# Middle pass of a three-pass kernel: the blur with corner matmuls, first all of f, then all of q, and three turns made by DMA transposes

## The chip, the cores and the metric

The kernel runs on one core of one Trainium2 chip. The metric is the device time of one execution in microseconds; the time before is the median of three runs, 6415.69 us (6414.79 to 6419.18). One more execution of the same kernel was profiled; its own time is 6415.08 us and the span of its trace 6413.3 us.

## The reference

x is (8192, 8, 16, 16) f32. Four layers follow, each of the form x = x + layer(group norm of x), with 4 groups of 2 channels.

```
x = x + L0(_gn(x))      # a tensor-train matrix on all 2048 features, plus a bias
x = x + L1(_gn(x))      # 3x3 convolution 8->8, batch norm over all images, relu
x = x + L2(_gn(x))      # edge-keeping blur, two iterations, then a threshold
x = x + L3(_gn(x))      # as L1 with other weights

# L2: mask = clip(x, 0, 1); twice:
filtered = blur(mask)                       # 7x7 gaussian, each channel alone
local_var = max(blur(mask * mask) - filtered ** 2, 0)
edge_weight = exp(-local_var * 10)
mask = edge_weight * filtered + (1 - edge_weight) * mask
# and at the end mask > 0.5 as 0 or 1
```

A batch norm needs sums over all images, so the work falls into three passes over 64 tiles of 128 images: pass 1 does L0 and the convolution of L1; pass 2 the norm and relu of L1, all of L2, and the convolution of L3; pass 3 the norm and relu of L3. The change touches pass 2 alone.

## The kernel before

The program is one block per pass, each engine with its own instruction list and semaphores between them; the order of the work on each engine is written out by hand in its function slot(t). Slot t works at several tiles at once: in pass 2 the blur of tile t, the residual and norm (x3) of tile t-1, the convolution of tile t-2, and the loads, relu and norm for the tiles t+1 to t+4. slots() runs slots -3 to 65, most of them in a loop of four.

In pass 2 rows hold an image per partition (128 images x 2048 features, 1 MB). The blur needs the transposed form, with image positions on the partitions: 256 positions are two halves h of 128, and per iteration it and channel group cg (4 of 8 channels) there are two output halves o. So a tile has 8 units u = 4*it + 2*cg + o, each of 512 columns (4 channels x 128 images). unit(t, it, cg, o) on TensorE (L888 to L902) makes f = blur(mask) in PSUM bank f_ps[o] from two f32 matmuls of 128x128 weights (one for each input half h), and then q = blur(mask squared) in q_ps[o] in the same way. f and q have one bank for each o.

What the other engines do for a unit: ScalarE fsquare (L989) fsq = f*f, and weigh (L996) weight = exp(-10 var); VectorE in differences (L1103) step = f - mask and var = q - fsq, in weighted (L1116) step = weight * step; GpSimd in update (L850) mask = mask + step after the first iteration, and ScalarE square (L998) the squared mask. After the second iteration threshold (L1128) on VectorE writes over (0 or 1, f16) in the transposed form.

The next steps for a tile before the change: TensorE turns over back to rows (L939, 16 transposes f16, into rows_ps, two banks), VectorE adds it to xs and gives x3 (L1149), takes its norm sums (norm_stats, L1095), GpSimd their root (L839), ScalarE writes x3hat (normalise, L1007), TensorE turns x3hat (L975, 16 transposes f32, into the banks ps), ScalarE copies them to f16 as x3T_hi (L1081) and VectorE writes the rest x3T_lo (L1123), and TensorE convolves them with 3 products of f16 parts (conv, L905). normalise also makes xhat of the next tile, whose transposes (L957) VectorE clips into mask (L1163). The order on TensorE in a slot is: units (0,0,o), conv 0 and 1 of t-2, over of t-1, units (0,1,o), xhat of t+1, units (1,0,o), conv 2 and 3, x3hat of t-1, units (1,1,o).

SP issues every DMA, in order: y load, then a wait for x3, x load, x3 store, a wait for y3, y3 store and statistics (L809 to L826). Pass 1 already turns its rows by DMA: turn_x (L459) in quarters and turn_x1 (L472) in whole rows, with norm_x1 (L664) on VectorE, high_x1 (L596) on ScalarE and low_x1 (L520) on GpSimd making the f16 parts in the row form before the turn.

Of the kernel before, what the change touches and what calls it, by code (L numbers as in the profile page):

```python
# [23 lines left out]
F16 = mybir.dt.float16  # L24
ALU = mybir.AluOpType
ACT = mybir.ActivationFunctionType

P = 128
# [679 lines left out]
def pass_2(nc, tiles, x1_d, y1_d, factor, offset, b_hi, b_lo, c_hi, c_lo, ident, ident16, x3_d, y3_d, stats_d):  # L708
# [9 lines left out]
    with ExitStack() as ctx:  # L718
# [16 lines left out]
        x3hat = sb("p2_x3hat", [P, FEAT])  # L735
# [4 lines left out]
        weight = sb("p2_weight", [P, 4, UNIT])  # L740

        step = sb("p2_step", [P, 8, UNIT])
        over = sb("p2_over", [P, 2, C, P], F16)
        x3T_hi, x3T_lo = sb("p2_x3T_hi", [P, W, P], F16), sb("p2_x3T_lo", [P, W, P], F16)
# [18 lines left out]
        ps = ps[2:] + ps[:2]  # L763
        rows_ps = [bank[:].bitcast(F16) for bank in ps[2:]]
# [18 lines left out]
        tr_over = sem("p2_tr_over")  # L783
        x3_done = sem("p2_x3_done")
        x3hat_done = sem("p2_x3hat_done")
        tr_x3, x3_hi_done, x3_lo_done = sem("p2_tr_x3"), sem("p2_x3_hi"), sem("p2_x3_lo")
# [16 lines left out]

        @block.sync
        def _(sp):
# [3 lines left out]
            def slot(t):  # L809
# [5 lines left out]
                if exists(t - 1, tiles):  # L815
                    sp.wait_ge(x3_done, t.times(2))
                if exists(f, tiles):
                    sp.dma_start(xs[:, f.place(4)], x1_d[f.times(1)]).then_inc(x_in[f.place(4)], 16)
                if exists(t - 1, tiles):
                    sp.dma_start(x3_d[t.times(1, -1)], x3[:]).then_inc(x3_stored, 16)  # L820
                if exists(t - 2, tiles):
# [11 lines left out]
        def _(pool):  # L833
# [5 lines left out]
            def root(t, i):  # L839

                pool.wait_ge(moments[i], t.times(1, 1))
                pool.tensor_tensor(ve[i][:], mv[i][:, :, 1], eps[:], ALU.add).then_inc(vared[i], 1)
# [22 lines left out]

            def slot(t):
                cur, nxt, prv, far = (exists(t + k, tiles) for k in (0, 1, -1, 2))
# [3 lines left out]
                if prv:  # L871
                    root(t - 1, 1)
                if cur:
                    update(t, 1)
                if exists(g, tiles):
                    add_relu(g, 0)
                if far:
                    root(f, 0)
                if exists(g, tiles):
                    add_relu(g, 1).then_inc(x2_done, 1)  # L880
# [4 lines left out]
        def _(pe):  # L885
            pe.wait_ge(blur_in, 16)

            def unit(t, it, cg, o):  # L888
                u = 4 * it + 2 * cg + o

                need(pe, fsq_done, t.times(8, u - 1))
                need(pe, diff_done, t.times(8, u - 1))
                pe.wait_ge(mask_done if it else mask_in, t.times(4, 2 * cg + 2))
                for h in range(2):
                    last = nc.tensor.matmul(f_ps[o][:], blur[:, h, P * o:P * o + P], flat(part(mask, t.place(2), cg, h)),  # L895
                                            start=(h == 0), stop=(h == 1))
# [460 lines left out]
```

## Time and profile before

| | us |
|---|---|
| median of three runs | 6415.69 |
| the profiled execution's own time | 6415.08 |
| span of its trace | 6413.3 |
| TensorE busy | 5739.4 (89%) |
| VectorE busy | 3475.8 (54%) |
| ScalarE busy | 2651.7 (41%) |
| GpSimd busy | 2027.6 (32%) |
| mean busy share of the DMA engines over the span, queue 1 | 40.6% |

Pass 1 ends before 3300 us, pass 2 does its blur from 3352 to 5863 us, and pass 3 fills the rest from about 5960 us on. The first stretch of rows 1 below is pass 2's blur, the second one slot of it. A record's duration holds the latency of its pipeline, so records of one engine overlap; the distance from one start to the next is what an instruction costs a busy engine. An f32 matmul shows as two records, each with its own weight load.

### The profile page before, as it was taken

The page shows a single profiled execution, that of the slowest core. Times are in us where ns is not written, and L with a number is a line of the kernel's source. Part 1 is how long each engine was busy: PE and PEld are TensorE (multiplying, and loading weights), DVE is VectorE, ACT ScalarE, POOL GpSimd, SP SyncE. Part 2 cuts the span into 40 slices and gives each one's busy share as a digit, 9 for nine tenths or more (in the row PEclk, how much of TensorE's full clock was granted, in tenths as well). Part 3 has the DMA queues.
Part 4 walks back from the last instruction along what each step waited for, and adds up shares of the span by engine and source line. Part 5 has one row for each costly group of instructions (what it writes and reads, how often), then busy time and mean ns, then how long its engine had stood idle before and what let it go on. Part 6 is the DMA issues. An engine that isn't in the chain of part 4 may idle for free. (4 is left out here: it accounts for less than half of the span.)

```text
span 6413.3 us, 85204 instructions
## 1 busy us (share of the span) xinstructions
PE 5739.4 (89%) x28328; PEld 3036.1 (47%) x28328; DVE 3475.8 (54%) x6477; ACT 2651.7 (41%) x4163; POOL 2027.6 (32%) x2127
## 2 busy tenths in 40 slices
PE   7999999999999999999949999999999999997000
PEld 4454445444544445444525555555555555554000
DVE  5333333333333333333338888888888888886333
ACT  3111111111111111111127777777777777763777
POOL 2333333333433333333313333333333333331000
PEclk9999999999999999999979999999999999998555
DMA  2444434443443344434432333223333333321999
GB/s 55 100 111 120 100 99 108 119 104 99 106 119 106 99 104 118 109 100 103 112 109 93 112 107 111 106 106 106 106 106 106 106 109 110 110 86 70 420 425 405
DMA packets 662433, 817.47 MB, mean 127 GB/s; under 512 B 575496, under 2 KB 579848, under 8 KB 580104
## 3 DMA queue, kind: packets, MB, share of 16 engines
q1 hardware_dynamic: 662160, 813.78, 40.6%
q8 instruction: 177, 2.90, 0.2%
q14 instruction: 96, 0.79, 0.0%
HBM read 340.74 MB, written 338.69 MB: 106 GB/s over the span
## 5 line engine op out<-in xcount | busy, mean ns | idle before, releaser
L566 PE MATMUL p_tt<-tt_hi,p_xT_hi 128*128 128x512 f16 x4096 | 1553.1, 379 | 24.4 <-DMA p_xT_lo<-p_x_lo 19.6
L566 PE MATMUL p_tt<-tt_lo,p_xT_hi 128*128 128x512 f16 x4096 | 1552.9, 379 | 0.0
L566 PE MATMUL p_tt<-tt_hi,p_xT_lo 128*128 128x512 f16 x4096 | 1552.9, 379 | 0.0
L655 DVE SCALAR_TENSOR_TENSOR p_x<-p_tt,p_x 128x512 f32<-128x512 f32 x256 | 177.0, 692 | 1520.7 <-PE p_tt L566 1520.7
L895 PE MATMUL p_f<-p_mask,p_blur 128*128 128x512 f32 x2048 | 966.6, 594 | 0.9 <-ACT p_fsq L989 0.9
L901 PE MATMUL p_q<-p_sq,p_blur 128*128 128x512 f32 x2048 | 962.5, 592 | 1.0 <-ACT p_sq L1005 1.0
L599 ACT ACTIVATE p_x_hi<-p_hat 128x512 f16<-128x512 f32 x256 | 161.1, 629 | 1938.2 <-DVE p_hat L673 1927.2
L857 POOL TENSOR_TENSOR p_mask<-p_mask,p_step 128x512 f32<-128x512 f32 x256 | 326.8, 1277 | 1352.0 <-DVE p_step L1121 1350.2
L566 PEld LDWEIGHTS p_tt<-tt_hi,p_xT_hi 128*128 128x128 f16 x4096 | 400.9, 98 | 506.8 <-DMA p_xT_lo<-p_x_lo 19.9
L566 PEld LDWEIGHTS p_tt<-tt_hi,p_xT_lo 128*128 128x128 f16 x4096 | 400.9, 98 | 483.7 <-issue 0.7
L566 PEld LDWEIGHTS p_tt<-tt_lo,p_xT_hi 128*128 128x128 f16 x4096 | 400.9, 98 | 475.0 <-issue 0.6
L901 PEld LDWEIGHTS p_q<-p_sq,p_blur 128*128 128x128 f32 x2048 | 389.0, 190 | 491.1 <-issue 472.6
L528 POOL TENSOR_TENSOR p_x_var<-p_x_mv,p_eps 128x1 f32<-128x1 f32 x256 | 106.0, 414 | 1529.2 <-DVE p_x_mv L662 1529.2
L895 PEld LDWEIGHTS p_f<-p_mask,p_blur 128*128 128x128 f32 x2048 | 374.7, 190 | 400.4 <-issue 398.6
L610 ACT ACTIVATE p_x_hi<-p_hat 128x512 f16<-128x512 f32 x256 | 147.1, 621 | 702.7 <-DVE p_hat L646 702.7
L1121 DVE SCALAR_TENSOR_TENSOR p_step<-p_weight,p_step 128x512 f32<-128x512 f32 x512 | 339.5, 683 | 179.9 <-ACT p_weight L996 179.3
L989 ACT ACTIVATE p_fsq<-p_f 128x512 f32<-128x512 f32 x512 | 304.0, 594 | 310.2 <-PE p_f L895 310.2
L1243 ACT ACTIVATE p_relu<-p_y,offset,factor 128x256 f32<-128x256 f32 x512 | 370.2, 806 | 143.7 <-DMA p_y<-y_rows 143.7
L1016 ACT ACTIVATE p_relu<-p_y,offset,factor 128x256 f32<-128x256 f32 x512 | 391.7, 828 | 60.3 <-DMA p_y<-y_rows 55.4
L585 PE MATMUL p_cv<-conv_hi,p_x1T_hi 128*128 128x256 f16 (+2 forms) x1408 | 376.0, 279 | 19.2 <-ACT p_y L619 12.3
L585 PE MATMUL p_cv<-conv_lo,p_x1T_hi 128*128 128x256 f16 (+2 forms) x1408 | 385.2, 278 | 0.0
L585 PE MATMUL p_cv<-conv_hi,p_x1T_lo 128*128 128x256 f16 (+2 forms) x1408 | 375.2, 278 | 0.0
(119 smaller groups left out, 8946.1 us busy)
## 6 DMA issues: line engine op xcount, KB each, us to landing
x_rows<-p_x SPq DMA_DIRECT2D x128, 1024.0 KB, 6.2
y_rows<-p_y SPq DMA_DIRECT2D x128, 1024.0 KB, 4.1
p_y<-y_rows SPq DMA_DIRECT2D x128, 1024.0 KB, 7.0
p_x<-x_rows SPq DMA_DIRECT2D x128, 1024.0 KB, 7.4
p_x<-in_x_dram SPq DMA_DIRECT2D x64, 1024.0 KB, 8.5
out_dram<-p_relu SPq DMA_DIRECT2D x64, 1024.0 KB, 9.1
p_xT_hi<-p_x_hi SPq DMA_TRANSPOSE x256, 2.4
p_xT_lo<-p_x_lo SPq DMA_TRANSPOSE x256, 2.5
```

The source lines that it names most:

```text
L566: last = nc.tensor.matmul(tt_ps[n % 2][:], a[:, k, :], group(b[:, k, :], n), start=(k == 0 and i == 0), stop=(k == BLOCKS - 1 and i == 2))
L585: last = nc.tensor.matmul(cv_ps[n % 2][:, o:o + P * (j1 - j0)], a[:, w_in, :], b[:, P * j0:P * j1], start=(i == 0 and v == 0), stop=(i == ...
L599: act.activation(part_of(x1_hi, g), hat[:, (g + 1) % 2, :].rearrange("p (w k) -> p w k", w=W), ACT.Copy).then_inc(x1_hi_done, 1)
L610: act.activation(group(x_hi, g), hat[:, g % 2, :], ACT.Copy).then_inc(x_hi_done, 1)
L655: dve.scalar_tensor_tensor(group(x1[:], g).rearrange("p (n k) -> p n k", k=W), tt_ps[g % 2][:].rearrange("p (k n) -> p n k", k=W), 1.0 / T ...
L857: pool.tensor_tensor(m, m, step[:, u, :], ALU.add).then_inc(mask_done, 1)
L895: last = nc.tensor.matmul(f_ps[o][:], blur[:, h, P * o:P * o + P], flat(part(mask, t.place(2), cg, h)), start=(h == 0), stop=(h == 1))
L901: last = nc.tensor.matmul(q_ps[o][:], blur[:, h, P * o:P * o + P], flat(part(sq, it, cg, h)), start=(h == 0), stop=(h == 1))
L989: act.activation(fsq[:, u % 4, :], f_ps[o][:], ACT.Square).then_inc(fsq_done, 1)
L1016: return act.activation(relu[:, HW * c:HW * c + HW].rearrange("b (h w) -> b h w", w=W), ys[:, t.place(2), :, H * c:H * c + H].rearrange("b ...
L1121: dve.scalar_tensor_tensor(step[:, u, :], weight[:, u % 4, :], 1.0, step[:, u, :], ALU.min, ALU.mult).then_inc(step_done, 1)
L1243: last = act.activation(relu[:, t.place(4), HW * c:HW * c + HW].rearrange("b (h w) -> b h w", w=W), ys[:, t.place(4), :, H * c:H * c + H]. ...
```

## The change

blur_pair(t, it, cg) takes the place of two units. It issues all of f for both output halves, then all of q. For each output half one full 128x128 matmul with the input half of the same number stays; the product with the other input half becomes a matmul with a 64x64 corner of the blur matrix (the rest of that block is zero), placed by tile_position at rows 0-63, columns 64-127, or at rows 64-127, columns 0-63. Its 512 columns stay. Which instruction raises f_done and q_done follows.

over and x3's f16 parts are turned by DMA transposes on SP's queue. over_rows goes to GpSimd, which adds it to xs (add_over) in place of VectorE. x3hat comes from VectorE (norm_x3) in place of ScalarE, x3_hi from ScalarE (high_x3) and x3_lo from GpSimd (low_x3), all in row form. exp writes var in place. differences is split in change and variance. The order on each engine is new: xhat is made two tiles ahead; in VectorE's list the norm sums of t+2 come first and those of t-1 sit between change and variance of pair (0,1).

```diff
@@ sync, slot(t), exists(t - 1)
+                    sp.wait_ge(over_done, t.times(2))
+                    for o in range(2):
+                        sp.dma_start_transpose(out=over_rows[:, :, o, :], in_=flat(over[:, o])).then_inc(over_in, 16)
                     sp.wait_ge(x3_done, t.times(2))
...
                     sp.dma_start(x3_d[t.times(1, -1)], x3[:]).then_inc(x3_stored, 16)
+                    sp.wait_ge(x3_lo_done, t.times(4))
+                    need(sp, conv_done, t.times(4, -4))
+                    for out, rows in ((x3T_hi, x3_hi), (x3T_lo, x3_lo)):
+                        sp.dma_start_transpose(out=out[:], in_=rows[:].rearrange("p w k -> p (w k)")).then_inc(x3T_in, 16)
@@ gpsimd
+            def add_over(t):
+                pool.wait_ge(over_in, t.times(32, 32))
+                need(pool, x3_stored, t.times(16))
+                need(pool, x3hat_done, t.times(4))
+                for j in range(2):
+                    at = slice(FEAT // 2 * j, FEAT // 2 * j + FEAT // 2)
+                    pool.tensor_tensor(x3[:, at], over_rows[:]...[:, at], xs[:, t.place(4), at], ALU.add).then_inc(x3_done, 1)
+            def low_x3(t, g):
+                pool.wait_ge(x3_hi_done, t.times(4, g + 1))
+                need(pool, x3T_in, t.times(32))
+                pool.tensor_tensor(part_of(x3_lo, g), part_of(x3hat, g), part_of(x3_hi, g), ALU.subtract).then_inc(x3_lo_done, 1)
+            # slot: update(t,0); add_over(t-1); root(t-1,1); update(t,1); root(t+2,0); low_x3(t-1,0..3); add_relu(t+3,0); add_relu(t+3,1)
@@ tensor
+            def blur_pair(t, it, cg):
...
+                for o in range(2):
+                    need(pe, fsq_done, t.times(8, u + o - 1))
+                    need(pe, diff_done, t.times(8, u + o - 1))
+                    nc.tensor.matmul(f_ps[o][:], blur[:, o, P * o:P * o + P], m[o], start=True, stop=False, skip_group_check=True)
+                nc.tensor.matmul(f_ps[0][low], blur[top, 1, P // 2:P], m[1][top], start=False, stop=True,
+                                 tile_position=(0, P // 2), skip_group_check=True).then_inc(f_done, 1)
+                nc.tensor.matmul(f_ps[1][top], blur[low, 0, P:P + P // 2], m[0][low], start=False, stop=True,
+                                 tile_position=(P // 2, 0), skip_group_check=True).then_inc(f_done, 1)
+                pe.wait_ge(sq_done[it], t.times(2, cg + 1))
+                # then the same four for q, from the squares s into q_ps, after var_done
+            # slot: pair 00; conv 0,1 (t-2); pair 01; xhat of t+1; pair 10; conv 2,3; pair 11
-                        for k in range(8):
-                            last = nc.tensor.transpose(rows_ps[j][:, P * k:P * k + P], over[:, k % 2, CG * j + k // 2, :], ident16)
-                        for k in range(4):
-                            last = nc.tensor.transpose(ps[j][:, P * k:P * k + P], blocks_of(x3hat[:])[:, :, 4 * j + k], ident)
@@ scalar, the new slot (calls in order; relu of t+3, y3 of t-2)
+            # fsquare 000, 001; weigh 000, 001; copy_y3 0, 1; relu 0, 1, 2; fsquare 010, 011; square(t,1,0); relu 3;
+            # weigh 010, 011; relu 4..7; fsquare 100, 101; high_x3(t-1); weigh 100, 101; square(t,1,1); square(t+1,0,0);
+            # copy_y3 2, 3; normalise(t+2); fsquare 110, 111; square(t+1,0,1); weigh 110, 111
-                    normalise(t - 1, 1, x3hat[:], x3[:], x3hat_done)
-                        act.activation(x3T_hi[:, 4 * j:4 * j + 4, :], ps[j][:]..., ACT.Copy).then_inc(x3_hi_done, 1)
+                    act.activation(part_of(x3_hi, g), part_of(x3hat, g), ACT.Copy).then_inc(x3_hi_done, 1)
@@ vector, the new slot (calls in order, pairs for both o)
+            # change 00; variance 00; weighted 00; norm_stats(t+2, 0); change 01; norm_stats(t-1, 1), after x3_done; variance 01;
+            # clip 0 (t+1); weighted 01; clip 1, 2, 3; norm_x3(t-1); change 10; variance 10; weighted 10; threshold(t,0);
+            # 8 bn_stats of y3 (t-2); change 11; variance 11; weighted 11; threshold(t,1)
-                        dve.tensor_tensor(x3[:, 1024 * j:1024 * j + 1024], rows_ps[j], ...
-                dve.tensor_tensor(x3T_lo[:, 4 * j:4 * j + 4, :], ps[j][:]..., x3T_hi[:, 4 * j:4 * j + 4, :], ALU.subtract).then_inc(x3_lo_done, 1)
+                    dve.tensor_scalar(part_of(x3hat, g), group(x3[:], g).rearrange("p (k w) -> p w k", w=W), mv[1][:, g, 0:1],
+                                      rstd[1][:, g:g + 1], ALU.subtract, ALU.mult).then_inc(x3hat_done, 1)
```

## Rows read from the trace of the kernel before

**Rows 1.** Stretches: us; busy PE, PEld, DVE, ACT, POOL; PEclk, DMA share, GB/s.

```profile
3351.90:5865.00 2513.10, 2509.63 (x11218) 1401.72 (x11218) 2047.55 (x3923) 1772.37 (x2775) 807.94 (x884) 1.00 0.30 104
...
4521.75:4561.25 39.50, 39.50 (x180) 22.14 (x179) 32.28 (x63) 28.09 (x44) 12.79 (x14) 1.00 0.31 107
```

**Rows 2.** Timeline of TensorE in that slot: start, us, instructions merged.

```profile
4528.62 0.27 PE L918 MATMUL p_b<-conv_hi,p_x3T_hi 128*128 128x256 f16 x1
...
4532.38 1.06 PE L939 MATMUL p_a<-ident,p_over 128*128 128x128 f16 x16
4533.28 1.94 PE L895 MATMUL p_f<-p_mask,p_blur 128*128 128x512 f32 x4
...
4540.20 1.04 PE L957 MATMUL p_b<-ident,p_xhat 128*128 128x128 f32 x8
...
4541.95 1.88 PE L895 MATMUL p_f<-p_mask,p_blur 128*128 128x512 f32 x4
...
4552.58 1.06 PE L975 MATMUL p_b<-ident,p_x3hat 128*128 128x128 f32 x8
...
4554.38 1.88 PE L895 MATMUL p_f<-p_mask,p_blur 128*128 128x512 f32 x4
```

**Rows 3.** The same of VectorE, with idle time and releaser.

```profile
4531.07 0.69 DVE L1121 SCALAR_TENSOR_TENSOR p_step<-p_weight,p_step 128x512 f32<-128x512 f32 x1 [1.06 <-ACT p_weight L996]
...
4534.34 2.35 DVE L1149 TENSOR_TENSOR p_x<-p_a,p_x 128x1024 f32<-128x1024 f16 x2
...
4537.80 2.46 DVE L1097 BATCH_NORM_STATS2 p_st<-p_x 128x6 f32<-128x512 f32 x4
4540.33 0.38 DVE L1100 BATCH_NORM_AGGREGATE p_mv<-p_st 128x2 f32<-128x6 f32 x4
...
4543.60 1.28 DVE L1163 TENSOR_SCALAR p_mask<-p_a 128x512 f32<-128x512 f32 x2
```

**Rows 4.** The same of GpSimd, then of ScalarE.

```profile
4531.84 1.27 POOL L857 TENSOR_TENSOR p_mask<-p_mask,p_step 128x512 f32<-128x512 f32 x1 [18.25 <-DVE p_step L1121]
...
4546.78 2.37 POOL L864 TENSOR_TENSOR p_x<-p_x,p_relu 128x1024 f32<-128x1024 f32 x1
4549.10 0.21 POOL L842 TENSOR_TENSOR p_ve<-p_mv,p_eps 128x4 f32<-128x4 f32 x1
...
4527.60 2.92 ACT L1011 ACTIVATE p_xhat<-p_x,p_shift,p_rstd 128x512 f32<-128x512 f32 x4
...
4553.27 1.05 ACT L1005 ACTIVATE p_sq<-p_mask 128x1024 f32<-128x1024 f32 x1
4554.22 0.59 ACT L989 ACTIVATE p_fsq<-p_f 128x512 f32<-128x512 f32 x1
```

**Rows 5.** Pass 1's rows parts by tile: duration ns min/median/max; then one on the timeline.

```profile
L673 DVE TENSOR_SCALAR p_hat<-p_x,p_x_mv,p_x_rstd x256: 710/717/1642, 108.0 to 3246.9; 128x512 f32<-128x512 f32 x128
...
3000.20 1.63 DVE L673 TENSOR_SCALAR p_hat<-p_x,p_x_mv,p_x_rstd 128x512 f32<-128x512 f32 x1 [0.72 <-POOL p_x_rstd L530]
...
3000.22 1.16 POOL L523 TENSOR_TENSOR p_x_lo<-p_hat,p_x_hi 128x512 f16<-128x512 f32 x1
```

**Rows 6.** SP's timeline in pass 1 (start, us of issue); then DMA us to landing.

```profile
3001.22 0.36 SPq L487 DMA_DIRECT2D p_x<-in_x_dram  x1
3005.10 3.60 SPq L478 DMA_TRANSPOSE p_x1T_hi<-p_x_hi  x1
3008.75 2.00 SPq L478 DMA_TRANSPOSE p_x1T_lo<-p_x_lo  x1
...
p_x1T_lo<-p_x_lo SPq DMA_TRANSPOSE x64, 4.4
```

**Rows 7.** The page's groups: busy us, mean ns of one, idle before.

```profile
L895 PEld LDWEIGHTS p_f<-p_mask,p_blur 128*128 128x128 f32 x2048 | 374.7, 190 | 400.4 <-issue 398.6
```

**Rows 8.** End of pass 2 by stretch, columns as in rows 1.

```profile
5874.00:5878.40 4.40, 0.20 (x2) 0.00 (x0) 0.30 (x4) 2.27 (x4) 1.51 (x4) 1.00 0.16 67
5878.40:5884.00 5.60, 4.28 (x19) 3.71 (x20) 3.96 (x11) 4.00 (x7) 0.00 (x0) 0.50 0.48 192
```

More of the change, by code:

```diff
@@ L874, in slot @@
                     update(t, 1)
+                if far:
+                    root(f, 0)
+                if prv:
+                    for k in range(GROUPS):
+                        low_x3(t - 1, k)
                 if exists(g, tiles):
                     add_relu(g, 0)
-                if far:
-                    root(f, 0)
-                if exists(g, tiles):
                     add_relu(g, 1).then_inc(x2_done, 1)
@@ L1141, in slot @@
                 if cur:
-                    differences(t, 0, 0, 1)
+                    change(t, 0, 0, 0)
+                    change(t, 0, 0, 1)
+                    variance(t, 0, 0, 0)
+                    variance(t, 0, 0, 1)
                     weighted(t, 0, 0, 0)
                     weighted(t, 0, 0, 1)
-                if prv:
-                    need(dve, x3_stored, t.times(16, -16))
-                    for j in range(2):
-                        dve.wait_ge(tr_over, t.times(2, j - 1))
-                        dve.tensor_tensor(x3[:, 1024 * j:1024 * j + 1024], rows_ps[j],
-                                          xs[:, (t - 1).place(4), 1024 * j:1024 * j + 1024], ALU.add).then_inc(x3_done, 1)
+                if far:
+                    dve.wait_ge(x2_done, f.times(1, 1))
+                    norm_stats(f, 0, xs[:, f.place(4)])
                 if cur:
-                    differences(t, 0, 1, 0)
+                    change(t, 0, 1, 0)
+                    change(t, 0, 1, 1)
                 if prv:
@@ L1164, in slot @@
                                           ALU.max, ALU.min).then_inc(mask_in, 1)
-                if cur:
-                    weighted(t, 0, 1, 1)
-                if far:
-                    dve.wait_ge(x2_done, f.times(1, 1))
-                    norm_stats(f, 0, xs[:, f.place(4)])
-                if cur:
-                    differences(t, 1, 0, 0)
+                        if j == 0 and cur:
+                            weighted(t, 0, 1, 0)
+                            weighted(t, 0, 1, 1)
+                elif cur:
+                    weighted(t, 0, 1, 0)
+                    weighted(t, 0, 1, 1)
+                if prv:
+                    norm_x3(t - 1)
+                if cur:
+                    change(t, 1, 0, 0)
+                    change(t, 1, 0, 1)
+                    variance(t, 1, 0, 0)
+                    variance(t, 1, 0, 1)
+                    weighted(t, 1, 0, 0)
+                    weighted(t, 1, 0, 1)
+                    threshold(t, 0)
                 if old:
@@ L1178, in slot @@
                 if cur:
-                    differences(t, 1, 0, 1)
-                if cur:
-                    differences(t, 1, 1, 0)
-                    weighted(t, 1, 0, 0)
-                    weighted(t, 1, 0, 1)
-                    threshold(t, 0)
-                    differences(t, 1, 1, 1)
-                if prv:
-                    for j in range(4):
-                        x3_low(t - 1, j)
-                if cur:
+                    change(t, 1, 1, 0)
+                    change(t, 1, 1, 1)
+                    variance(t, 1, 1, 0)
+                    variance(t, 1, 1, 1)
                     weighted(t, 1, 1, 0)
                     weighted(t, 1, 1, 1)
-                if nxt:
-                    differences(t + 1, 0, 0, 0)
-                if cur:
                     threshold(t, 1)
```

194 lines of the change are left out of this document (95 added, 99 removed).

## The prediction

> **What bounds the kernel now.** I read the page's slices first: TensorE is full in all of passes 1 and 2. The change touches pass 2 alone, so the stretches by engine come next. In pass 2's blur TensorE works 2509.6 of 2513.1 us at a granted clock of 1.00, with the other engines far below [rows 1]. In one slot it has no gap in 39.50 us, while VectorE is busy 32.28, ScalarE 28.09, GpSimd 12.79 [rows 1]. So a slot costs TensorE's own sum, and every us taken off it is a gain until another engine, or a chain through several, ends later. VectorE leaves only 7.2 us of room, and that is the question of this change.
>
> **TensorE's sum.** Two units take 6.92 us on the timeline (xhat's turn starts at 4540.20, the pair's first f at 4533.28), less 0.05 for the slower first one: 6.87 for 8 f32 matmuls of 512 columns, 0.86 each. Two convolution banks take 3.76 (4528.62 to 4532.38), over's turn 0.90 (to 4533.28), xhat's 1.75 (4540.20 to 4541.95), x3hat's 1.80 (4552.58 to 4554.38) [rows 2]. Check: 4 x 6.87 + 2 x 3.76 + 0.90 + 1.75 + 1.80 = 39.45.
> The two turns go: minus 2.70, leaving 36.8. Of the 32 f32 matmuls 16 stay full and 16 become 64x64 corners of the same 512 columns. A phase (f or q of a pair) is two full ones and two corners. One after the other a phase costs 4 x 0.86 = 3.43, as now; wholly side by side 3 x 0.86 = 2.57. Each f32 matmul is two records; if the instructions start in order, the second record of the first corner can run beside the first of the second corner, and no more: three half steps of 0.43 for the two corners, 3.0 a phase. No row of the trace has two matmuls in different parts of the array, so both ends stay open: the slot's TensorE sum is 29.9, 33.3 or 36.7. I take the middle.
> The Trainium skill speaks both for and against: TensorEngine Tiling (Array Packing), Tiling Modes, Key Properties, says that different tiles run in parallel, and also that a change of the tiling mode drains the engine, which here happens twice a phase. No run yet shows either; by the first alone the sum would be 29.9, and the second is what the slower rival below prices.
>
> **The other engines.** VectorE loses the x3 add (2.35 for two) and four x3_low (0.60 each; two of the like form take 1.28, the last 0.68) [rows 3], and gains four norm_x3. The same form in pass 1 takes 0.71 at the median and up to 1.64; the long ones lie beside GpSimd's subtraction (start 3000.20 against 3000.22, 1.16 long) [rows 5]. Here low_x3 of group g comes just when norm_x3 of g+1 or g+2 runs, so I take 0.85 each, ends 0.63 and 1.6: 3.4. VectorE: 32.3 - 2.35 - 2.4 + 3.4 = 30.9. ScalarE loses x3hat (like xhat, 2.9 [rows 4]) and four f16 copies and gains four: 25. GpSimd gains two adds of 1024 columns at 2.32 (4546.78 to 4549.10) [rows 4] and four subtractions of 1.16 [rows 5]: 12.8 + 4.6 + 4.6 = 22. None reaches 39.5, and VectorE is above TensorE only if the corners overlap wholly. So loads alone would give 31 to 37 us a slot.
>
> **The chain.** Engines take their work in order, and the moved steps make one chain through all of them. I walk a slot from S, where TensorE starts pair 00, with middle phases of 3.0 us.
> q of pair 00 ends at 6.0. VectorE takes 0.60 for each variance, ScalarE's exp follows, both weighted are done by 8.5. GpSimd's two updates of 1.25 [rows 4] end at 10.5.
> over's last threshold ends at about S + 4.2. Its two transposes go on SP's queue behind the y load, issued about at S. In pass 1 two transposes of twice the size are issued 3.9 us after such a load; the first starts at 3005.10, and the second, issued at 3008.75, lands 4.4 later: 8.05 in all [rows 6]. Half of that is 4, all of it 8; I take 5.5 to 6, so over is back in rows at S + 10, hidden behind the updates. (If all of it is paid, 12.2, 1.7 us later than what covers it.)
> add_over: 2 x 2.32, to 15.2. VectorE reaches the norm sums of t-1 earlier, at 14.5, and waits. They take 2.54 + 0.38 [rows 3]: 18.2. Then VectorE runs without a gap: two variances 1.2, four clips and two weighted 3.6, four norm_x3 3.4, two change and two variance 2.4: 28.8. This is what the new order puts in a row: variance 01 and change 10, which TensorE's banks wait for, stand behind x3's sums and norm.
> ScalarE can make exp 10 only now (b: 29.4), and behind it in its list stand square 11, square 00 of t+1 (0.95 each, 4553.27 to 4554.22), two y3 copies (1.0), xhat of t+2 (2.85) and only then fsquare 110 (0.59 with its latency, 0.5 taken) [rows 4]: 35.8. f of pair 11 has been ready since about 30.5. change 110 on VectorE adds 0.65: 36.5, and then the first f of the next slot may write bank f_ps[0]. Hops between engines cost 0.08 where a row shows one (4531.07 + 0.69 against 4531.84) [rows 3, 4]; some of the ten are in my sums, so I add 0.3: 36.8 us a slot.
> TensorE enters the chain only by q of pair 00: with full overlap 5.15 in place of 6.0 gives 36.0; with none 6.9 gives 37.7, where TensorE's own 36.7 is about the same. So the slot is 36.0 to 37.7 whatever the corners do, and TensorE gets a gap of about 3.5 us ahead of each slot in the middle case.
> Late transposes of x3 are hidden: x3_lo ends near 29.5, both land by 38, and the convolution that reads them starts at S + 6 of the next slot (42.8).
>
> **The sum.** There are 64 slots with a blur: (39.5 - 36.8) x 64 = 173 less. The tail after the last blur has nothing to hide behind and gets longer: over's turn 0.9 becomes about 4.5, the add 2.35 becomes 4.7, x3hat's turn with its f16 parts (about 3.3) becomes two 16-block transposes of 8 plus 1.5 for the parts; together 12 more. 6415.1 - 173 + 12 = 6254, against the profiled execution's 6415.1, which lies 0.6 below the median; I don't correct for that.
>
> **Rivals.**
> (a) Corners that cost more than full matmuls: slower. The place is each change between full and corner matmuls. In the trace weight loads are hidden beside matmuls; if a change of the array's shape keeps a load from running ahead, a phase pays up to four exposed pairs of load and drain. A weight load of an f32 record takes 0.19 [rows 7]; four of them exposed are 0.8 a phase and give 36.7 + 6.4 = 43.1 a slot, 6415 + 3.6 x 64 + 12 = 6657. It decides above 39.5, that is from 0.35 a phase over serial corners. For it: no row shows such a matmul. Against it: over's 16 transposes, each with a load of its own, take 0.90, 0.06 each, so loads do run ahead where the shape stays [rows 2].
> (b) The clock. After a gap TensorE's granted clock had fallen from 1.00 to 0.50, and the 5.6 us behind it ran at 0.50 [rows 8]. That gap held 0.20 us of work in 4.4 us, and mine is 3.5 without any. If mine lowers it too, pair 00 takes 9 in place of 6 and all of the chain comes 3 later: 39.8 a slot, 6446, about no gain. The Trainium skill (TensorE: Matmul & The Clock Gate, What's actually happening) says that the throttled state is the default and activity releases it; by that rule, the trace agrees with 0.50 after its gap, a longer wait would cost clock as well as time, and this rival gains.
> (c) A shorter chain: over lands and norm_x3 runs sooner than I take, or ScalarE reaches fsquare 110 early, and the slot comes near VectorE's 30.9 plus the gaps that it can't lose (some 3 us): 34, 6415 - 352 + 12 = 6075. Against it: the stretch from x3's sums to fsquare 110 is 20 us in which nearly every step is back to back.
> (d) The transposes come late, at S + 12.2 or later: 38.5 to 39, 6350 to 6395. For it: they share one queue with 1 MB loads.
>
> **How the numbers follow.** Forecast 0.58, with its own range 6203 (36.0 a slot) to 6312 (37.7); (a) 0.10, (b) 0.06, (c) 0.17, (d) 0.09. The range takes in (c) and the forecast and the near part of (d): 6065 to 6345. Within 0.2% (13 us), about what a measurement of this kernel tells from no change, lies only a part of (a), (b) and (d): 0.03. Faster is the rest of the forecast, (c) and (d): 0.84. Slower: 0.13.
>
> **What would show it.** Right: TensorE busy about 33 us of a slot of 36 to 37, with one gap of 3 us ahead of f of pair 00, ended by VectorE's change; VectorE busy 85%, a wait of under 1 us for x3 from GpSimd; clock 1.00; the tail longer. Wrong: corner records that start one after the other or with gaps (the sum of a phase is read at once); VectorE waiting for x3 for 2 us or more (d); a PEclk under 1 in the slices of pass 2 (b); a slot under 35 (c). The blur over 2513 us long would make the forecast wrong in sign.

## The result: 90 us slower, where 162 us less was forecast

The changed kernel takes 6505.95 us (median of four, 6505.23 to 6509.16) against 6416.29 for the kernel before in the same series; the ratio is 1.014 (95% interval 1.0123 to 1.0158). The forecast was 6254, with a range of 6065 to 6345. Its sign was wrong. A time below is the median over all executions of a run; one execution of e2 (12483.93 us) and one of e10 (23387.74 us) were far slower than their fellows, and the ratios leave them out.

The extra time is in pass 2. From the first f to the last q the blur takes 2589.5 us (3350.06 to 5939.60) against 2513.1 [rows 1]: 76 more. From there to the last matmul of the convolution it takes 42.2 us against 26.7: 15 more, where 12 was forecast. The blur begins 1.8 us earlier. 76.4 + 15.5 - 1.8 = 90.

Stretches of the changed kernel, columns as in [rows 1]: the steady part, one slot (from f of pair 00 to the next f of pair 00), its last 5.6 us, and then the f phase of pair 00 and what follows it:

```profile
3700.00:5800.00 2100.00, 1796.61 (x7497) 762.67 (x7496) 1800.23 (x3074) 1334.46 (x2048) 1286.60 (x1022) 0.92 0.51 141
4476.70:4517.44 40.74, 34.67 (x146) 14.87 (x147) 35.34 (x62) 26.10 (x40) 25.17 (x20) 0.92 0.52 145
4511.80:4517.44 5.64, 0.09 (x2) 0.03 (x1) 5.64 (x11) 3.69 (x6) 4.50 (x2) 0.82 1.10 221
4517.44:4522.65 5.21, 5.21 (x9) 1.44 (x9) 4.15 (x7) 1.23 (x2) 0.00 (x0) 0.54 0.99 368
4522.65:4535.00 12.35, 12.35 (x59) 5.42 (x57) 7.97 (x17) 8.36 (x13) 7.10 (x4) 1.00 0.23 43
```

The slot went from 39.50 to 40.74 us although TensorE has less to do. It does nothing for 5.6 us, and the f phase behind the gap runs at a granted clock of 0.54 and takes 5.21 us. TensorE's timeline shows the gap and what ended it, and a later phase at full clock:

```profile
4517.44 3.75 PE L935 MATMUL p_f<-p_mask,p_blur 128*128 128x512 f32 x4 [5.55 <-DVE p_step L1122]
...
4532.22 1.98 PE L943 MATMUL p_q<-p_sq,p_blur 128*128 128x512 f32 x4
4534.13 0.64 PE L944 MATMUL p_q<-p_sq,p_blur 64*64 64x512 f32 x1
4534.14 0.64 PE L946 MATMUL p_q<-p_sq,p_blur 64*64 64x512 f32 x1
4534.61 0.59 PE L944 MATMUL p_q<-p_sq,p_blur 64*64 64x512 f32 x1
4534.62 0.59 PE L946 MATMUL p_q<-p_sq,p_blur 64*64 64x512 f32 x1
```

The two corners start 0.01 us apart, record by record: they overlap wholly. The phase still takes 2.92 us (4532.22 to 4535.14, where xhat's turn starts), 0.35 more than three full matmuls at 0.86. Of the 0.35, 0.20 lies ahead of the first corner (1.91 us from the phase's start, where two full matmuls are 1.71) and 0.15 from there to the next matmul (1.01 against 0.86).

VectorE's list ended the gap. Its timeline in the last part of the slot, GpSimd's beside it, and ScalarE's:

```profile
4542.57 3.02 DVE L1145 TENSOR_SCALAR p_x3hat<-p_x,p_mv,p_rstd 128x512 f32<-128x512 f32 x4
4545.51 1.27 DVE L1122 SCALAR_TENSOR_TENSOR p_step<-p_f,p_mask 128x512 f32<-128x512 f32 x2
4546.71 1.27 DVE L1132 SCALAR_TENSOR_TENSOR p_var<-p_q,p_fsq 128x512 f32<-128x512 f32 x2
4548.08 2.43 DVE L1139 SCALAR_TENSOR_TENSOR p_step<-p_var,p_step 128x512 f32<-128x512 f32 x2
4550.43 4.39 DVE L1154 SCALAR_TENSOR_TENSOR p_over<-p_mask,p_step 128x512 f16<-128x512 f32 x2
4554.75 2.70 DVE L1205 BATCH_NORM_STATS2 p_y_st<-p_y 128x6 f32<-128x256 f32 x8
4557.37 1.27 DVE L1122 SCALAR_TENSOR_TENSOR p_step<-p_f,p_mask 128x512 f32<-128x512 f32 x2
...
4561.15 1.29 DVE L1154 SCALAR_TENSOR_TENSOR p_over<-p_mask,p_step 128x512 f16<-128x512 f32 x2
...
4546.14 5.38 POOL L898 TENSOR_TENSOR p_x_lo<-p_x3hat,p_x_hi 128x512 f16<-128x512 f32 x4
4551.48 5.56 POOL L884 TENSOR_TENSOR p_x<-p_x,p_relu 128x1024 f32<-128x1024 f32 x2
...
4554.22 1.07 ACT L1006 ACTIVATE p_fsq<-p_f 128x512 f32<-128x512 f32 x2
```

Two instructions of line 1154 (threshold) take 4.39 us while GpSimd adds, and 1.29 us ten microseconds later, when GpSimd is idle; two of line 1139 (weighted) take 2.43 against 1.29. Line 1132 (variance, at 4546.71), which reads one operand from PSUM, keeps its 1.27 beside the first of GpSimd's low_x3. The two instructions of threshold one by one (duration ns min/median/max), against 0.68 for such a one in the kernel before:

```profile
L1154 DVE SCALAR_TENSOR_TENSOR p_over<-p_mask,p_step x2: 1636/2235/2834, 4550.4 to 4552.0; 128x512 f16<-128x512 f32 x2
```

The Trainium skill names a cause (GPSIMD Engine Reference, 1. Specifications): GpSimd's SBUF interfaces are shared with VectorE, and VectorE's instructions with two SBUF inputs contend. The trace agrees: of VectorE's instructions in this slot only such ones are long, with the 2.83 us above; the runs without the neighbour are below.

ScalarE had finished fsquare 110, which change 110 waits for, by 4554.8 and the second one by 4555.3; VectorE got to change 110 at 4557.37.

### The profile page after: what moved, and what is told of

Same layout as the page of the kernel before. It is cut to its first block and busy times, and to the rows that moved or that the text cites. A ratio compares the mean times of both kernels' runs of the same rounds, so it can differ in the third digit from the quotient of the medians.

```text
span 6503.6 us, 81638 instructions
## 1 busy us (share of the span) xinstructions
PE 5447.1 (84%) x26280; PEld 2567.5 (39%) x26280; DVE 3649.0 (56%) x6349; ACT 2521.2 (39%) x3907; POOL 2813.4 (43%) x2511
## 5 line engine op out<-in xcount | busy, mean ns | idle before, releaser
L935 PE MATMUL p_f<-p_mask,p_blur 128*128 128x512 f32 x1024 | 602.2, 718 | 349.4 <-DVE p_step L1122 346.8
L877 POOL TENSOR_TENSOR p_mask<-p_mask,p_step 128x512 f32<-128x512 f32 x256 | 368.7, 1460 | 790.8 <-DVE p_step L1139 790.6
L1012 ACT ACTIVATE p_var<-p_var 128x512 f32<-128x512 f32 x512 | 314.8, 632 | 658.2 <-DVE p_var L1132 658.2
L943 PE MATMUL p_q<-p_sq,p_blur 128*128 128x512 f32 x1024 | 508.9, 620 | 22.3 <-ACT p_sq L1021 19.1
L935 PEld LDWEIGHTS p_f<-p_mask,p_blur 128*128 128x128 f32 x1024 | 204.4, 222 | 569.3 <-issue 566.0
L1139 DVE SCALAR_TENSOR_TENSOR p_step<-p_var,p_step 128x512 f32<-128x512 f32 x512 | 404.5, 831 | 19.3
L1111 DVE BATCH_NORM_STATS2 p_st<-p_x 128x6 f32<-128x512 f32 x512 | 316.1, 681 | 80.3 <-POOL p_x L892 56.6
```

What stands on the lines that cost most here:

```text
L877: pool.tensor_tensor(m, m, step[:, u, :], ALU.add).then_inc(mask_done, 1)
L935: nc.tensor.matmul(f_ps[o][:], blur[:, o, P * o:P * o + P], m[o], start=True, stop=False, skip_group_check=True)
L943: nc.tensor.matmul(q_ps[o][:], blur[:, o, P * o:P * o + P], s[o], start=True, stop=False, skip_group_check=True)
L1012: act.activation(var[:, u % 4, :], var[:, u % 4, :], ACT.Exp, scale=-10.0).then_inc(weight_done, 1)
L1111: dve.bn_stats(st[i][:, g, :], group(source, g))
L1139: dve.scalar_tensor_tensor(step[:, u, :], var[:, u % 4, :], 1.0, step[:, u, :], ALU.min, ALU.mult).then_inc(step_done, 1)
```

## Experiments

Times are medians; ratios are to the kernel before in the same series (medians 6416.5 to 6417.7).

**Does TensorE's work matter? (e1_full_blocks)** The changed kernel, each corner a full block again (f shown, q likewise):

```diff
-                nc.tensor.matmul(f_ps[0][low], blur[top, 1, P // 2:P], m[1][top], ..., tile_position=(0, P // 2)).then_inc(f_done, 1)
-                nc.tensor.matmul(f_ps[1][top], blur[low, 0, P:P + P // 2], m[0][low], ..., tile_position=(P // 2, 0)).then_inc(f_done, 1)
+                for o in range(2):
+                    nc.tensor.matmul(f_ps[o][:], blur[:, 1 - o, P * o:P * o + P], m[1 - o], ...).then_inc(f_done, 1)
```

> The changed kernel with each 64x64 corner matmul replaced by the full 128x128 block, so TensorE gets 1.0 us more work in a pair-phase couple. Theory A (the slot is set by the chain over VectorE and GpSimd, and the 5.5 us gap ahead of each slot halves the clock for f of pair 00): the gap shrinks to about 3, the clock stays at 1.00, q of pair 00 ends 6.9 us after the slot's start in place of 8.1, the slot goes from 40.75 to 39.5 and the time falls to about 6425, although TensorE works more. Theory B (the slot is set by TensorE and by its changes of shape): 4 us more a slot without the shape changes' 0.35 a phase back, so 1 to 3 us more a slot, 6570 to 6700.

Measured: 6504.72, ratio 1.0133 (1.0116 to 1.015), the same as with corners; neither number that was expected (6425, or 6570 and more) came. TensorE's gap shrank to 2.1 us and the slot stayed. So TensorE's sum does not set the slot, and the corners are worth nothing in this order. The clock still falls behind the shorter gap, as two stretches show (the gap, and the pair behind it, columns as above), and so the f phase behind it takes 5.21 us (4521.80 to 4527.01), as long as with corners:

```profile
4519.67:4521.80 2.13, 0.00 (x0) 0.03 (x1) 2.13 (x7) 0.14 (x1) 0.99 (x1) 1.00 1.22 282
4521.80:4529.70 7.90, 7.90 (x15) 3.44 (x16) 5.53 (x9) 2.42 (x4) 0.00 (x0) 0.78 0.96 297
...
4521.80 3.52 PE L935 MATMUL p_f<-p_mask,p_blur 128*128 128x512 f32 x4 [2.13 <-DVE p_step L1120]
4525.12 2.06 PE L937 MATMUL p_f<-p_mask,p_blur 128*128 128x512 f32 x4
4527.01 1.88 PE L942 MATMUL p_q<-p_sq,p_blur 128*128 128x512 f32 x4
```

What the corners save in that phase, the lower clock behind the longer gap takes back. Of the 52 such phases between 3700 and 5800 us, 9 ran at full clock (3.5 us), and the slots behind those take 39.1 to 39.2 (41.8 to 42.0 once in four slots), near the 39.5 that was expected with the clock at 1.00.

**The clock alone (e2_warm_gap).** Filler work in the gap, whose result nothing uses:

```diff
                     blur_pair(t, 1, 1)
+                if cur and old and nxt:
+                    for _ in range(20):
+                        nc.tensor.matmul(ps[0][:, 0:3 * P], c_lo[:, 0:P], c_hi[:, 0:3 * P], start=True, stop=True)
```

> The changed kernel with 20 f16 matmuls of 384 columns (0.16 us each, 3.2 us, into a bank that is free there) behind pair 11 of each full slot, in the gap; their result is not used. Theory A: they keep the clock at 1.00, f of pair 00 takes 2.9 us and not 5.2, and the slot falls by 2.3 to 38.4: about 6356. Theory B (the low clock hides under something else that ends later): no change, 6500 to 6510. If the remaining gap of 2 us still lowers the clock: no change either, and PEclk in the slices stays 9.

Measured: 6448.7, ratio 1.0048 (1.0032 to 1.0064): 57 us back, where 150 were expected if the clock stayed up and none if it fell. 2.1 to 2.2 us of the gap stayed in every slot, and the clock did both. Two neighbouring slots, TensorE's timeline and the f phase as a stretch:

```profile
4498.05 1.96 PE L935 MATMUL p_f<-p_mask,p_blur 128*128 128x512 f32 x4 [2.19 <-DVE p_step L1125]
...
4536.48 2.38 PE L935 MATMUL p_f<-p_mask,p_blur 128*128 128x512 f32 x4 [2.21 <-DVE p_step L1125]
...
4498.05:4500.94 2.89, 2.89 (x9) 0.84 (x9) 2.79 (x5) 1.23 (x2) 0.00 (x0) 1.00 0.99 352
4536.48:4540.69 4.21, 4.21 (x9) 0.94 (x9) 4.11 (x7) 1.23 (x2) 0.00 (x0) 0.67 0.97 350
```

Between 3700 and 5800 us 24 of the 52 phases took 2.9 us and 28 took 4.2 to 4.6. A slot behind a phase at full clock takes 38.4 us, the 38.4 that was expected; behind a slow one it takes 40.1, and one slot in four takes 41.5 to 42.1 whatever its clock. So the clock is worth 2.3 us of the changed kernel's slot (40.7), and by itself it does not bring the kernel to the one before. What decides between the two clocks behind the same gap is open.

**ScalarE's order (e3_fsquare_first).** fsquare of pair 11 ahead of normalise(t+2):

```diff
-                if exists(t + 2, tiles):
-                    normalise(t + 2)
                 if cur:
                     fsquare(t, 1, 1, 0)
                     fsquare(t, 1, 1, 1)
+                if exists(t + 2, tiles):
+                    normalise(t + 2)
```

> The changed kernel with ScalarE's fsquare of pair 11 ahead of xhat of t+2 (2.9 us earlier). As the prediction's walk had it, ScalarE ends the gap: 2.9 us less a slot and 6320 or less. Theory A now (VectorE, slowed beside GpSimd in threshold(t,0), 4.39 us in place of 1.28, ends it): fsquare is ready early for nothing, the time stays within 10 us of 6506.

Measured: 6508.64, ratio 1.0143 (1.0126 to 1.016): no change, as theory A had it, and TensorE's wait for line 1122 is 287 us as before. The last link is not ScalarE, where the prediction had put it, but VectorE.

**GpSimd's additions away from threshold (e5_adds_early).** The sum of x and relu moves to the head of the slot, for tile t+2, behind a wait for over:

```diff
+                if far:
+                    if prv:
+                        pool.wait_ge(over_done, t.times(2))
+                    add_relu(f, 0)
+                    add_relu(f, 1).then_inc(x2_done, 1)
                 if cur:
                     update(t, 0)
...
-                if exists(g, tiles):
-                    add_relu(g, 0)
-                    add_relu(g, 1).then_inc(x2_done, 1)
```

> The changed kernel with GpSimd's two adds of relu moved from the slot's end to its start (for tile t+2, behind a wait for threshold(t-1,1)), where GpSimd idles 11 us. Theory A: threshold(t,0) has only low_x3's tail beside it and falls from 4.4 to about 2 us, change of pair 11 comes 2.1 earlier, the gap is near 3.4: 38.6 a slot, 6370, and 6220 if the clock stays up. Theory B (GpSimd does not slow VectorE): threshold stays at 4.4, time within 10 us of 6506 or later because weighted 00 waits.

Measured: 6362.19, ratio 0.9912 (0.9895 to 0.9928), where 6370 was expected: 144 us back from one move on an engine that is 62% busy. It changes the place of the sum too, so the next two runs take contention by itself.

**Contention alone, and both terms (e12_no_adds, e13_no_adds_warm).** Nothing is moved; both kernels leave out the sum of x and relu but for 8 columns of each 1024, and the second has the filler matmuls of e2 as well:

```diff
-                return pool.tensor_tensor(x, x, relu[:, FEAT // 2 * half:FEAT // 2 * half + FEAT // 2], ALU.add)
+                return pool.tensor_tensor(x[:, 0:8], x[:, 0:8], relu[:, FEAT // 2 * half:FEAT // 2 * half + 8], ALU.add)
```

> The changed kernel with GpSimd's addition of x and relu (two instructions over 128x1024, 5.6 us a slot at its end) cut to 8 columns each, so that most of that sum is left out; nothing is moved. Contention theory: threshold of channels 0, now 4.39 us for two beside that addition, comes down to 1.3 to 2.0; weighted of the third pair stays near 2.4 (it runs beside the low parts of x3 on GpSimd). VectorE reaches the change of the last pair 2.4 to 3.0 us earlier, ScalarE's square (2.1 us ahead of it now) takes over: gap before f of pair 00 from 5.55 to 3.0 to 3.4 us, slot 38.2 to 38.7, time 6506 - 64 x (2.0 to 2.5) = 6346 to 6378. Rival (the slot is set by the way through the norm sums and exp, the slowed VectorE only fills its wait): slot stays above 40, 6470 or more.

Measured: 6346.81, ratio 0.989 (0.9874 to 0.9907), 159 us less than the changed kernel. Threshold and weighted by line (busy us, mean ns), first in the changed kernel, then in this one:

```profile
L1139 DVE SCALAR_TENSOR_TENSOR p_step<-p_var,p_step 128x512 f32<-128x512 f32 x412 | 324.4, 828 | 15.5
L1154 DVE SCALAR_TENSOR_TENSOR p_over<-p_mask,p_step 128x512 f16<-128x512 f32 x206 | 291.2, 1454 | 0.0
```

```profile
L1139 DVE SCALAR_TENSOR_TENSOR p_step<-p_var,p_step 128x512 f32<-128x512 f32 x436 | 342.8, 827 | 16.2
L1154 DVE SCALAR_TENSOR_TENSOR p_over<-p_mask,p_step 128x512 f16<-128x512 f32 x220 | 192.3, 914 | 0.0
```

and VectorE's threshold(t,0) and TensorE's gap in one slot:

```profile
4513.39 2.25 DVE L1154 SCALAR_TENSOR_TENSOR p_over<-p_mask,p_step 128x512 f16<-128x512 f32 x2
...
4518.99 3.56 PE L935 MATMUL p_f<-p_mask,p_blur 128*128 128x512 f32 x4 [3.41 <-DVE p_step L1122]
```

Threshold fell from 1454 to 914 ns; two of them still take 2.25 beside low_x3, a little over the 2.0 expected. Weighted stayed, and the gap came down to 3.41 us, as expected. The clock still falls: 53 of 55 f phases behind a gap took 4.2 us or more, most of them 4.5. In the steady part of the changed kernel no engine waits for the sum that is left out here, so what its absence gives back is VectorE's time beside it.

> As the run without the addition, and 20 filler matmuls of TensorE behind q of the last pair, in its gap (their result is used by nothing). Theory that both terms missing in the sum are contention and clock: with both taken away the slot comes to the 36.8 of the prediction plus 0.35 for each of its phases on the chain (f of pair 00, q of 00 and f of 01: about 1), 37 to 38, time 6270 to 6330. Rival (a third term is missing): slot 38.2 or more, 6346 or more, though the clock reads 0.98 or more in f of pair 00.

Measured: 6275.02, ratio 0.978 (0.9764 to 0.9796), inside the 6270 to 6330 expected: another 72 us. From 3700 to 5600 us the granted clock is 1.00. Successive norm sums of y3 on VectorE give the slots:

```profile
4407.04 2.70 DVE L1208 BATCH_NORM_STATS2 p_y_st<-p_y 128x6 f32<-128x256 f32 x8
4443.31 2.69 DVE L1208 BATCH_NORM_STATS2 p_y_st<-p_y 128x6 f32<-128x256 f32 x8
4480.25 2.70 DVE L1208 BATCH_NORM_STATS2 p_y_st<-p_y 128x6 f32<-128x256 f32 x8
4519.94 2.70 DVE L1208 BATCH_NORM_STATS2 p_y_st<-p_y 128x6 f32<-128x256 f32 x8
4556.32 2.70 DVE L1208 BATCH_NORM_STATS2 p_y_st<-p_y 128x6 f32<-128x256 f32 x8
...
4491.45 1.29 DVE L1128 SCALAR_TENSOR_TENSOR p_step<-p_f,p_mask 128x512 f32<-128x512 f32 x2 [3.53 <-issue]
```

36.3, 36.9, 39.7 and 36.4 us: three slots of four are at the 36.8 of the prediction (the last line is VectorE's timeline at the head of the long one). In the fourth VectorE stands idle for 3.53 us ahead of change 00 and the trace shows nothing that it waited for. It comes once in four slots, and the loop has four slots; that it is the loop's jump is likely, not shown. The Trainium skill (Runtime: NRT & Kernel Launch, Instruction fetch mechanics) says that a taken branch to code outside the sequencer's window stalls for a fetch; one such stall in a loop of four slots would look like this, and no run here tells it from another cause. In the changed kernel one slot in four takes 41.7 against 40.7.

**The pair form on the kernel before (e9_corners_alone).** Turns on TensorE, and the old order of VectorE and ScalarE:

```diff
-                    unit(t, 0, 0, 0)
-                    unit(t, 0, 0, 1)
+                    blur_pair(t, 0, 0)
```

> The kernel before with the pair-wise blur and its corners alone; the turns stay on TensorE, VectorE's and ScalarE's lists stay. TensorE's sum is 4 x 5.85 + 7.5 + 0.9 + 1.75 + 1.8 = 35.4 us a slot. Theory A (the turns and their new order are the half that costs): 36 to 37.5 a slot, 6210 to 6310, faster than before. Theory B (the corner matmuls cost the time): slower than before.

Measured: 6630.89, ratio 1.0333 (1.0315 to 1.035), where 6210 to 6310 was expected. TensorE waits inside the f phase:

```profile
4516.03 1.10 PE L898 MATMUL p_f<-p_mask,p_blur 128*128 128x512 f32 x2 [1.63 <-DVE p_step L1114]
4529.12 1.10 PE L898 MATMUL p_f<-p_mask,p_blur 128*128 128x512 f32 x2 [1.54 <-DVE p_step L1111]
4538.02 1.10 PE L898 MATMUL p_f<-p_mask,p_blur 128*128 128x512 f32 x2 [2.82 <-DVE p_step L1111]
```

The second output half's f needs the bank that change(o=1) frees, and in the old list that stands behind the variance of o=0, whose q now ends with the pair, and behind what the list has in between (norm sums, or weighted and threshold). The corner phases themselves are as short as above (4518.06 to 4520.98 for q of the first), so it is not the corner matmuls that cost the time: the gain in TensorE's sum (4 us a slot) is turned into waits.

**An order cut to the pairs, turns still on TensorE (e10_corners_order, e11_order_full).** The calls on VectorE, in short; the edit goes pair by pair, and not over both pairs at once as the expectation puts it, and ScalarE's list is changed to match:

```diff
+                    # change 00; variance 00; weighted 00; norm_stats(t+2); x3 add (t-1); change 01; norm_stats(t-1); variance 01;
+                    # weighted, clips; change 10; variance 10; weighted 10; threshold(t,0); y3 sums; x3_low; pair 11 likewise
```

> The kernel before with the pair form of the blur (corners of f, then corners of q, both pairs' halves apart) and, on VectorE and ScalarE, an order cut to it: differences and steps of both pairs of a slot (change a, change b), then both variances, then the weighted products, then the norm sums of two slots later. The turns stay on TensorE, the sums stay where they were on GpSimd. Theory (the pair form alone lost 213 us because change of the second pair sat behind work on VectorE that waits for the first pair's q): with the order mended TensorE's waits inside the f phase go, its sum of 35.4 us a slot and VectorE's 32.3 set the pace, slot 35.5 to 36.5, time 6417 - 64 x (3 to 4) = 6160 to 6230. Rival (a phase of corners ends later for its results than a full one, whatever the order): slot at or above 39.5, 6417 or more. Second rival (the order helps, and the chain through GpSimd then sets the slot as in the short-chain runs): slot 37 to 38, 6260 to 6320.

> The same order as the run with corners, but each blur matmul over the full 128x128 block. TensorE's sum is then that of the kernel before, 39.45 us a slot. If TensorE sets the slot in both: 6417 within 15, and the difference to the run with corners is the worth of the corners, about 4 us a slot, 200 to 250 us. If the chain sets the slot in both (second rival), this run stands within 30 us of the one with corners or the order loses here: 6430 or more.

Measured: 6696.79 (ratio 1.0436, 1.0415 to 1.0457) and 6795.67 (1.059, 1.0572 to 1.0608): both forecasts missed (6160 to 6230, and 6417). The times lie where the rivals had them, above 6417 and above 6430, but not for the first rival's reason, since the full blocks lose more than the corners. The waits inside the f phase are gone. With corners TensorE waits 3.9 us a slot for ScalarE's copies of y3, which stand behind two exp that wait for VectorE's variances, and 1.3 us for ScalarE's x3hat, and VectorE for fsquare. TensorE's timeline with corners:

```profile
4511.85 1.17 PE L979 MATMUL p_b<-ident,p_x3hat 128*128 128x128 f32 x8 [1.33 <-ACT p_x3hat L1014]
4516.87 1.97 PE L979 MATMUL p_a<-ident,p_x3hat 128*128 128x128 f32 x8 [3.85 <-ACT p_y L1025]
```

My order made a longer chain of its own. What the two runs show together is only that in one fixed order the corners can be worth 99 us.

**A shorter chain (e6_short_chain, e7_stats_last, e8_short_chain_full).** To the early additions: xhat of t+1 made early on ScalarE, fsquare 11 right behind the square of pair 11, and on VectorE change 11 ahead of threshold(t,0):

```diff
                     weighted(t, 1, 0, 0)
                     weighted(t, 1, 0, 1)
+                    change(t, 1, 1, 0)
+                    change(t, 1, 1, 1)
                     threshold(t, 0)
+                    variance(t, 1, 1, 0)
+                    variance(t, 1, 1, 1)
```

> The adds early as in e5, and three moves that keep long work out of the stretch between x3's norm and the next slot's first f: xhat of t+1 made right behind fsquare 00, fsquare of pair 11 right behind square 11, change of pair 11 ahead of threshold(t,0). All of the change's arithmetic stays. Theory A: x3_done comes about 17.8 us after the slot's start and the next slot can begin 17.5 later: 35.3 us a slot, 6417 - 3.9 x 64 + 12 = about 6180, PEclk at 1.00 for most of it. Theory B (the DMA transposes or the corner matmuls themselves cost the time): the order does nothing beyond e5, 6340 to 6370.

> e6 with y3's eight bn_stats behind threshold(t,1) in place of ahead of weighted 11. over is ready 2.7 us earlier, but VectorE's own list at the slot's start is as long: theory A says within 0.5 us a slot of e6 (32 us), and earlier only if the turn of over was late in e6. If over's turn is what x3 waits for: 1.5 to 2.5 us a slot less than e6, 6020 to 6090.

> e6 with full 128x128 blocks in place of the corners. Now the chain is short, TensorE's own sum of 36.7 us should be the slot: 6417 - 2.5 x 64 + 12 = about 6270, 90 above e6. If the chain still sets the slot as in e1, it equals e6.

Measured: 6296.01 (0.981, 0.9794 to 0.9827), 6298.27 (0.9815) with the sums of y3 behind threshold(t,1), and 6302.43 (0.9819, 0.9803 to 0.9835) with full blocks. The first is between its two theories (6180, and 6340 to 6370); the other two came as the chain theory had them, near the first, and the 6 us between corners and full blocks are inside the intervals. The gap ahead of pair 00 is gone. A wait ahead of q of pair 10 has come in its place (TensorE), while VectorE stands idle for x3 with q of pair 01 long ready:

```profile
4521.06 3.75 PE L944 MATMUL p_q<-p_sq,p_blur 128*128 128x512 f32 x4 [3.18 <-DVE p_var L1133]
...
4517.04 2.47 DVE L1112 BATCH_NORM_STATS2 p_st<-p_x 128x6 f32<-128x512 f32 x4 [2.30 <-POOL p_x L892]
...
4520.22 1.29 DVE L1133 SCALAR_TENSOR_TENSOR p_var<-p_q,p_fsq 128x512 f32<-128x512 f32 x2 [0.26 <-issue]
```

**The variances in that idle time (e14_variance_first, e15_variance_full).**

```diff
+                    variance(t, 0, 1, 0)
+                    variance(t, 0, 1, 1)
                 if prv:
                     dve.wait_ge(x3_done, t.times(2))
                     norm_stats(t - 1, 1, x3[:])
-                if cur:
-                    variance(t, 0, 1, 0)
-                    variance(t, 0, 1, 1)
```

> The short-chain run with one more move: on VectorE the variances of pair 01 stand ahead of the norm sums of x3, in the 2.3 us in which it waited for x3. TensorE's wait for them before q of pair 10 (142 us in the steady part, 2.6 to 3.2 each) goes, and with it the low clock behind it (q of 10 took 3.75 there against 1.96). If the way through TensorE set the slot: 1.0 to 2.5 us less a slot, 6296 - 64 x (1.0 to 2.5) = 6136 to 6232. Rival (the way through x3, exp and the updates of the mask sets it, and VectorE only swaps its work): 6296 within 15.

> The same order with each blur matmul over the full 128x128 block (4 us more of TensorE a slot). If TensorE is now near the bound, the corners are worth 30 to 150 us (about 0.5 to 2.3 us a slot): this run that much above the one with corners. If the chain still sets the slot: within 15 of it.

Measured: 6235.02 (0.9717, 0.9704 to 0.973) with corners, 3 us above its expected range, and 6267.23 (0.9764, 0.9751 to 0.9777) with full blocks, as expected. One slot of the first, then 3700 to 5600 us of the first and of the second:

```profile
4502.85:4538.50 35.65, 32.88 (x148) 14.25 (x146) 33.91 (x61) 25.88 (x41) 24.52 (x20) 1.00 0.59 163
...
3700.00:5600.00 1900.00, 1745.17 (x7627) 761.33 (x7627) 1748.19 (x3136) 1340.86 (x2081) 1266.56 (x1040) 0.98 0.59 158
...
3700.00:5600.00 1900.00, 1900.00 (x7546) 1005.30 (x7545) 1753.94 (x3095) 1366.78 (x2064) 1257.14 (x1032) 1.00 0.58 157
```

With corners it is 182 us faster than the kernel before and 271 faster than the changed one, with the changed kernel's operations and only their order changed (the additions, xhat, fsquare 11, change and variance 11, variance 01). In the slot shown the clock reads 1.00, and VectorE is the fullest engine with 33.9 of 35.65 us; over the long stretch the clock is 0.98, and TensorE waits about 2 us a slot (110 us in all) for VectorE's clips of the mask. With full blocks TensorE has no gap in 1900 us and a slot is 36.8, which is the 39.45 less the two turns of the prediction: there TensorE's own sum is the bound. The corners are worth 32 us here, 0.5 a slot of the 4 that they take off TensorE, since the chain takes over below; in the same place they were worth about 6 in the short-chain order and nothing in the changed kernel.

## Why the prediction was wrong, step by step

- **TensorE's sum: right, and without weight.** 33.3 us was taken, 32.9 is what the last run shows at full clock. That it came out so is luck, two errors that cancel: the corners overlap wholly (2.57 a phase was the bound for that), and 0.35 a phase is lost at the changes between full and corner matmuls. Both clauses of the Trainium skill's tiling rule (TensorEngine Tiling (Array Packing), Tiling Modes, Key Properties) that the prediction cited fit: the tiles run in parallel, and the changes of shape cost. Rival (a) was right in kind; it needed 0.35 a phase over serial corners (3.43), and with full overlap the phase is 2.92.
- **VectorE at 30.9 us: the step that failed.** It is 35.3 in the profiled slot. norm_x3 was sized well (3.0 against 3.4), and so was the rest; 4.2 of the 4.4 us more are weighted 10 (2.43 in place of 1.29) and threshold(t,0) (4.39 in place of 1.29), which read both operands from SBUF while GpSimd works. The rows of pass 1 had shown a slowdown of this kind (0.71 alone, 1.63 beside a GpSimd subtraction) [rows 5], there on an instruction with one tensor input, and I priced it for the new instructions alone, not for those that were there already and now lie beside a GpSimd with twice its work (25.2 us a slot; 22 was forecast, 12.8 before).
- **VectorE's list was not walked to its end.** The chain left VectorE at S + 28.8 and came back to it at 35.8 for change 110, by way of ScalarE. Between stand weighted 10, threshold(t,0) and the sums of y3, behind exp 10 at 29.4; at 1.2, 1.2 and 2.6 they end at 34.4, a margin of 1.4 us that was never written down. Contention took 4.2 (1.14 and 3.10). Against the trace, with S = 4517.44: fsquare 110 ends at 37.4, 1.6 late, less than the clock below costs; change 110 frees the bank at 40.7 in place of 36.5.
- **The clock, rival (b), given 0.06: it happened.** The phase behind the gap took 5.21 us against 2.92 at full clock, 2.3 more, of the 3 that the rival priced, and everything behind it in the chain is 2.2 to 2.7 later (x3 added at 17.5 against 15.2). It was named a rival when its own gap of 3.5 us was part of the forecast; it belonged into the sum (behind gaps of 3.4 us in e12 the phase was slow in nearly every slot). Alone it would have made 36.8 + 2.3 = 39.1 a slot, still a small gain. The Trainium skill's rule that the throttled state is the default and activity releases it (TensorE: Matmul & The Clock Gate, What's actually happening), which the prediction weighed, would have put the clock in the sum; the 0.54 behind the gap agrees with it.
- **The sum of the two.** 40.74 less 2.3 (clock) less 2.5 (VectorE's 4557.37 behind ScalarE's first fsquare of the pair, done by 4554.9) is 35.9, and the run with both taken away has 36.3 to 36.9 in three slots of four. By times: 6506 - 159 (contention) - 72 (clock) = 6275, and the 21 above 6254 are less than the 3 us that one slot in four loses there (16 x 3 = 48).
- **The turns: right.** over's two transposes were issued at 4521.85 and were back in time; VectorE waited 0.73 us for x3. Rival (d) did not occur (its own 38.5 a slot gives 6363, not 6350, and so lay outside the stated range). The longer tail came as forecast, 15 against 12.
- **Rival (c), 34 a slot:** not in this order, but its direction was: with five moves the same operations take 35.65 in most slots.

## What to carry to other kernels

When work moves to GpSimd, price again every VectorE instruction with two SBUF operands that will lie beside it, not only the new ones, and walk each engine's list through to the instruction that ends the chain, with the margin written down. If the sum has a gap on TensorE, the lowered clock behind it is a term of the sum, with both of its values, since the same gap gave either. Work saved on the engine that was the bound is worth its price only until the chain takes over: the same corners gave 0, about 6, 32 and 99 us in four orders, so mend the order first and then measure the saving.

## What the runs showed of the hardware

- VectorE's scalar_tensor_tensor over 128x512 f32 with both operands in SBUF took 0.68 us alone and 1.64 and 2.83 beside GpSimd's tensor_tensor; with one operand in PSUM it did not change (1.27 for two). GpSimd was slowed too: its sum over 128x1024 had a mean of 2.80 us, and 2.36 in the kernel before. Beside norm_x3 (tensor_scalar, 4542.57 to 4545.59), which itself stayed short, GpSimd's small instructions of the root took 0.56, 0.68 and 1.50 us, and 0.20, 0.20 and 1.01 five us earlier.
- Two f32 matmuls on 64x64 corners that share no rows or columns started 0.01 us apart and ran side by side. A phase of two full matmuls and two such corners took 2.92 us, where three full matmuls take 2.57.
- Behind gaps of 2.0 to 2.2 us on TensorE the f phase was slow in 31 of 40 slots in e1 (clock 0.78 over the pair shown) and in 28 of 52 in e2 (0.67), and at full clock in the others; behind 3.4 us it was slow in 52 of 53 in e12, and behind 5.6 us in all 51 of the changed kernel (0.54).
- VectorE lost about 3.5 us once in four slots in e13 with no releaser that the trace shows; why is open.
